# Gathers of the two middle segments issued two per TensorE step from the segment's end, scatters one step ahead

**Profiler page.** The page is one execution under the profiler, slowest core; times in us unless marked ns, Lnnn a source line. Parts: engine busy times, 40 slices in busy tenths (PEclk is TensorE's granted clock), DMA queues, the critical chain, the costliest instruction groups (busy, mean ns, idle before and its releaser), DMA issues.

```text
span 1126.4 us, 25371 instructions
## 1 busy us (share of the span) xinstructions
PE 727.7 (65%) x8523; PEld 610.8 (54%) x8524; DVE 761.7 (68%) x1889; ACT 561.1 (50%) x1197; POOL 509.2 (45%) x704
## 2 busy tenths in 40 slices
PE   0049087895779486967788747668778818926800
PEld 0038086664767386747766536546656707815700
DVE  8987957696669767795759965466556606704797
ACT  7539920394118710592038754335556607704854
POOL 2114234264426543374427667665664271171075
PEclk9999589896989798998889855799999958956955
DMA  7808799927995399909950012113344323322224
GB/s 288 316 5 248 244 385 367 352 98 264 386 347 219 135 374 332 373 10 359 387 235 1 10 65 84 40 48 107 126 120 127 112 56 107 111 69 76 89 78 147
DMA packets 120744, 205.48 MB, mean 182 GB/s; under 512 B 18380, under 2 KB 43480, under 8 KB 119768
## 3 DMA queue, kind: packets, MB, share of 16 engines
q1 hardware_dynamic: 112984, 188.66, 47.4%
q0 software_dynamic: 7680, 15.74, 4.7%
HBM read 167.40 MB, written 36.96 MB: 181 GB/s over the span
## 4 chain that ended last, share of the span: by engine, by line
issue 31%; PE 24%; POOL 20%; DVE 11%; ACT 7%; another core or an unknown queue 5%; DMA 2%; POOLq 1%; SPq 0%; ACTq 0%; DVEq 0%
PE bank L1186 9%; POOL zbuf L612 6%; PE bank L1205 5%; POOL rstd_of L601 4%; POOL toep L685 3%; PE bank L1021 3%; PE bank L999 2%; DVE glu_work L1786 2%; POOL sums L592 1%; DMA toep<-kernels_dram 1%; PE bank L1145 1%; ACT glu_work L958 1%; ACT toep L895 1%; ACT ln_tmp L884 1%
## 5 line engine op out<-in xcount | busy, mean ns | idle before, releaser
L1186 PE MATMUL bank<-toep 128*128 128x256 f16 x1248 | 166.7, 283 | 73.2 <-issue 39.1
L1021 PE MATMUL bank<-zbuf,toep 128*128 128x128 f16 (+3 forms) x3328 | 146.1, 206 | 94.9 <-DVE zbuf L1401 72.3
L1021 PEld LDWEIGHTS bank<-zbuf,toep 128*128 128x128 f16 x3328 | 142.4, 102 | 99.3 <-issue 51.1
L1186 PEld LDWEIGHTS bank<-toep 128*128 (+1 forms) x1248 | 120.3, 101 | 106.1 <-issue 88.9
L612 POOL TENSOR_TENSOR zbuf<-zbuf,w_cur 128x256 f32<-128x256 f32 x120 | 91.2, 761 | 141.0 <-DVE zbuf L1465 141.0
L670 POOL DMA_INDIRECT z_sorted<-toep x120 | 120.0, 1000 | 67.1 <-remote 29.8
L1465 DVE TENSOR_REDUCE zbuf<-bank 128x256 f32<-128x512 f32 x128 | 87.0, 687 | 72.6 <-PE bank L1021 72.6
L1056 PE MATMUL bank<-wo_cur,glu_work 128*128 128x256 f32 x512 | 134.3, 407 | 2.6 <-ACT glu_work L829 2.2
L1786 DVE TENSOR_TENSOR glu_work<-bank,glu_work 128x512 f32<-128x512 f32 x104 | 71.7, 689 | 81.2 <-issue 41.8
L829 ACT ACTIVATE glu_work<-bank,unscale_cur 128x512 f32<-128x512 f32 x64 | 42.8, 668 | 162.9 <-PE bank L1043 162.8
L685 POOL DMA_INDIRECT toep<-y_sorted,toep x64 | 69.9, 1092 | 110.8 <-DMA y_sorted<-toep 91.9
(11 more groups left out here) (269 smaller groups left out, 1500.9 us busy)
## 6 DMA issues: line engine op xcount, KB each, us to landing
toep<-kernels_dram SPq DMA_DIRECT2D x104, 1024.0 KB, 14.0
glu_work<-kernels_dram SPq DMA_DIRECT2D x16, 1024.0 KB, 14.2
toep<-z_sorted SPq DMA_DIRECT2D x88, 128.0 KB
y_sorted<-toep SPq DMA_DIRECT2D x88, 128.0 KB
z_sorted<-ln_tmp SPq DMA_DIRECT2D x3, 3072.0 KB, 23.5
toep_last<-kernels_dram SPq DMA_DIRECT2D x8, 1024.0 KB, 14.1
hres<-in_x SPq DMA_DIRECT2D x1, 4096.0 KB, 13.1
toep<-in_x SPq DMA_DIRECT2D x1, 4096.0 KB, 23.9
```

The costliest lines, as they stand in the source:

```text
L1021: last = MM(dst[:, d * (B // 4):, :], toep_slot(g)[:, c, d * P:(d + 1) * P, k], z_conv[:, 0:QUADS - d * (B // 4), g * GROUP + c].rearrange ...
L1186: last = MM(out[:, piece % 2 * XP:(piece % 2 + 1) * XP], w1_row[:, pw, bass.ds(e + piece * P, P)], xT_s[:, px * XP:(px + 1) * XP], start=( ...
```

**Starting point.**

| | before |
|---|---|
| median of 3 runs | 1132.31 us |
| profiled execution, its own time | 1128.13 us |
| its span | 1126.4 us |
| PE (TensorE) busy | 727.7 us, 65% |
| DVE busy | 761.7 us, 68% |
| ACT busy | 561.1 us, 50% |
| POOL busy | 509.2 us, 45% |
| scatters (line 670) | 120, mean 1000 ns |
| gathers (line 685) | 64 at 1092 ns and 56 at 983 ns |

**Computes.**

```python
gating = x @ router_w.T                       # 8192 tokens x 8 experts
topk_weights, selected_experts = jax.lax.top_k(softmax(gating), 2)
for e in range(8):
    ew = jnp.sum(topk_weights * (selected_experts == e), axis=-1, keepdims=True)
    h = x @ w1[e].T                           # 128 -> 512
    y = h[:, 256:] * silu(h[:, :256]) @ w2[e].T   # 256 -> 128
    out = out + y * ew
x = x + layernorm(out)
```

**Change tried.** The wait in front of each transfer is counted differently. The first 36 scatters wait for two quads more (never more than all 16). Later transfers, from the forty-first on, wait for the step `(d - 36) // 2 - 1` instead of `(d - 36) // 2 - 4`. The gathers of segments 1 and 2 no longer use the running count: their pairs wait for step `DENSE_STEPS + FIRSTS[g] + XTS[g] + 2` and one step more for each pair, which is 60 to 75 for segment 1 and 83 to 98 for segment 2. In the kernel before, their waits were for steps 50 to 65 and 66 to 81.

```diff
+LEAD = 1
...
-            def in_step():
+            def in_step(stored=None):
                 d = transfers[0]
                 transfers[0] += 1
                 if d < 36:
                     if d % 3 == 0:
-                        pool.wait_ge(s_z2T, 4 + d // 3)
-                elif d % 2 == 0 and d >= 46:
-                    pool.wait_ge(s_hid, (d - 36) // 2 - 4)
+                        pool.wait_ge(s_z2T, min(6 + d // 3, QUADS))
+                    return
+                if stored is None:
+                    step, second = (d - 36) // 2 - LEAD, d % 2
+                else:
+                    step, second = stored
+                if 0 < step < STEPS:
+                    if second == 0:
+                        pool.wait_ge(s_hid, step)
...
                 for k in range(2):
                     for t in range(first, first + n):
-                        in_step()
+                        i_g = 2 * (first - SEGMENTS[g][0]) + k * n + t - first
+                        in_step((DENSE_STEPS + FIRSTS[g] + XTS[g] + 2 + i_g // 2, i_g % 2) if 0 < g < SEGS - 1 else None)
                         nc.gpsimd.indirect_dma_start(
```

**Outcome.** The kernel now needs 4.1% less time.

The changed kernel takes 1084.92 us (median of 4 runs, 1082.47 to 1091.16) against 1132.99 us: a ratio of 0.959, 95% interval 0.9544 to 0.9635, or 41 to 52 us faster. The profiled execution was the slowest of the four, 1091.16 us with a span of 1089.4 us, so the two traces stand only 37.0 us apart. The changed kernel's trace also reached its first scatter 4.9 us later than the other (640.54 and 635.68 us), though both programs are the same up to there; behind that point it is 41.9 us shorter, and 6 us of the 48 between the medians have no place in this pair of traces.

The account below looks back on a forecast made before the run. TensorE's steps were taken to set the end, with the last segment's gathers behind them unchanged. The sum was 1132 - 16.5 - 18.3 - 10 - 8 = 1079 us, stated as 1080, range 1062 to 1106 us.

Parts of the forecast that it names:

- The front: Ahead of segment 1's gathers, two bursts of scatters broken up: about 10 us back at the router's quads, 8 at dense steps.
- the tail: Behind the last expert step, the last segment's 32 gathers start only once it is stored; this stretch stays as it is.
- the two segments: Gathers of segments 1 and 2, each spread over 16 steps instead of one burst: 16.5 and 18.3 us saved.
- The step price: A TensorE step with two gathers beside it costs 3.36 us, against 2.22 us with none.
- The first term: At the router's quads, three scatters a quad from the eighth quad on should give back about 10 us.
- the second term: At the first dense steps, four fewer scatters ahead of the third step should give back 8 us.
- free of cost: Scatters held back to later steps: their deadlines lie many steps later, so starting them later costs nothing.
- The strongest rival: In segments 1 and 2, paired gathers fill the queue like a burst: 32 steps at 4.6 us, 1138 us; chance of slower 0.04.

**Why the prediction was right, and where two of its terms missed.**

**The main cause.** POOL issued the gathers of each middle segment one every 1.25 us, 28 in a row in segment 1 and all 32 in segment 2, and in such a burst TensorE hardly issued: 4.8 steps in 45.4 us, where 2.22 us is an undisturbed step. Single matmuls stood apart inside one group of 12, at waits that the profile puts down to no other engine, and for 14.7 us TensorE waited for VectorE, which stood still too. The timeline of the kernel before shows such matmuls, and the one long gap between gathers:

```profile
892.26 0.95 POOL L685 DMA_INDIRECT zbuf<-y_sorted,toep  x1 [26.25 <-DMA y_sorted<-toep]
...
899.54 0.27 PE L1186 MATMUL bank<-toep 128*128 128x256 f16 x1 [0.54 <-issue]
900.95 0.38 PE L1186 MATMUL bank<-toep 128*128 128x256 f16 x2 [1.14 <-issue]
...
926.27 0.94 POOL L685 DMA_INDIRECT zbuf<-y_sorted,toep  x1 [0.30 <-issue]
932.33 1.41 POOL L685 DMA_INDIRECT zbuf<-y_sorted,toep  x1 [5.11 <-remote]
```

The change lets them go mostly in pairs, each waiting for a TensorE step. With this part put alone into the kernel before, it took 1083.96 us against 1125.2 on the same chip (ratio 0.9621); the whole change has 0.959. From the first gather of segment 1 to that of segment 2, which holds 23 steps, the traces of the two kernels have 87.3 and 70.0 us, and from there to that of segment 3, 23 steps again, 90.8 and 68.6. The front, from the first scatter to the first gather of segment 1, is only 2.3 us shorter, and the tail 0.1.

**The time.** I forecast 1080 us; the kernel takes 1084.92. The direction, the part that carries it and the range hold. But of the 52.8 us that I had added up, the traces have 17.3 + 22.2 us in the two segments and 2.3 in the front, 41.8, and the medians are 48.1 us apart; some 6 us lie between the profiled executions and the others and are not placed. The front was put too high by 15.7 us and the segments too low by 4.7, so it is in part luck that the total came within 5 us.

**The step price was right.** I took 3.36 us for a step with two gathers from a stretch of the kernel before; afterwards it was 3.35 in segment 1 and 3.27 in segment 2 (188 matmuls, 15.7 steps, in 51.2 us).

**The two segments were sized a little low.** I had 16.5 and 18.3 us. The traces show 17.3 and 22.2. The term was mis-sized in segment 2 by 3.9 us. I had counted 12 free steps behind the burst at 2.22 us, but the trace of the kernel before has 181 matmuls, 15.1 steps, in the 37.0 us from 1025 us on, 2.45 us a step at 0.92 of the full clock: 2.8 us for 12 steps. The 16 paired steps at 3.27 and not 3.36 us are 1.4 us more.

**The front missed: 18 us forecast, about 3 found.** Ahead of segment 1's gathers I had counted 10 us for the router's quads and 8 us for the first dense steps, and nothing for scatters that start later. The first term was nearly right: holding the first scatters back by two quads cut the distance between quads 10 and 11 from 15.5 to 7.1 us, and the first dense step starts 52.2 to 52.3 us behind the first scatter in the four profiled kernels with that edit, 60.5 to 60.7 us in the four without. But in the kernel before with this edit alone the total did not move (1127.54 against 1125.2 us, ratio 1.001, interval 0.9989 to 1.0031). The same scatters are issued later, at the dense steps: 17 and not 11 between the first and the third, which then stood 24.9 us apart and not 16.6. In the changed kernel, where the later scatters are one step behind TensorE and not four, ten scatters fall there and the distance is 16.5 us, so the second term, 8 us for the dense steps, brought nothing by itself. And the scatters held back for that lead run beside later steps, which I had called free of cost: six transfers are three more steps at 3.36 us (with two transfers each) and not 2.22 (with none), 3.4 us as an estimate from the kernel before. From the third dense step to the first gather of segment 1 the changed kernel takes 185.5 us, and the one before 179.3; the other profiled kernels took 180.2 and 182.0 us with the tighter lead, and 176.3 to 177.7 with the old one. Over the whole front, four profiled runs with the old scatter waits took 253.7 to 256.6 us and three with both new ones 248.9 to 254.3, 3.4 us apart in the mean and overlapping. The reasoning step that failed: that a shortened row of transfers gives back its time. The transfers do not go away, and each must be followed to the place where it runs now.

**The tail was right.** Segment 2's last gather is issued 18.7 us ahead of segment 3's first, and the tail takes 56.0 us as before (56.1).

**The strongest rival** had the pairs keep a queue as full as a burst does, at 4.6 us a step and 1138 us in all; no measured stretch gives that step price, and 32 such steps come to 1137. It was the right worry with the wrong trigger. Groups of eight at the same mean rate took 1113.65 us (ratio 0.9896 to before), so bunching costs by itself: 8.2 to 8.8 us for eight in a row, 1.1 to 1.2 us for a pair over undisturbed steps. Two in a row cost far less, and the paired steps took 3.35 and 3.27 us.

**What a burst does it with.** It is no queue of data. With each gather cut to 64 of its 128 rows the kernel took 1131.96 us against 1130.99, both bursts as long and as starved as before. And in the kernel before nothing piles up: a gather is about 32 packets, and the view of the DMA queues (packets, MB, share of 16 engines) has the packets of four gathers in 5 us, one gather's each 1.25 us, early in the first burst (897 to 902 us) and late in it (917 to 922 us):

```profile
q0 software_dynamic: 127, 0.26, 19.3%
...
q0 software_dynamic: 127, 0.26, 19.5%
```

The last gather of that row is issued at 926.27 us. The view from 927.2 to 929.0 us has its packets, and from 929.0 to 931.3 us, while TensorE still stood, there were none:

```profile
q0 software_dynamic: 33, 0.07, 14.2%
q1 hardware_dynamic: 95, 0.08, 13.2%
```

The Trainium skill, in "Perfetto Trace Analysis" (section DMA Instruction — SWDGE (GPSIMD)), says that the profiler's end of such an instruction is the end of generating descriptors and not of moving data. The trace agrees: 31 of those 33 packets are moved between 927.7 and 928.4 us, behind the record's end at 927.2 us.

With a pause of 0.60 us on POOL between two gathers, with no wait for TensorE, the kernel took 1068.63 us (ratio 0.9437), 2.61 us a step while segment 1's gathers run. So a break on POOL between two gathers is enough, and tying the gathers to TensorE's steps is one way to get some of it. ScalarE and VectorE stand still for long in the burst as well; this is the waits view of before from 897 to 931 us (engine, line, waited for: us in total, times, longest us):

```profile
ACT toep L947 <- remote: 18.5, 1, 18.5
...
ACT glu_work L938 <- remote: 8.9, 1, 8.9
DVE glu_work L1786 <- issue: 8.8, 1, 8.8
PE bank L1205 <- issue: 8.5, 9, 1.7
```

The Trainium skill, in "SBUF — State Buffer" (section SBUF: two separate sides), has GpSimd and VectorE share a pair of ports by an exclusive lock, and says that TensorE and ScalarE wait for nobody there. Here TensorE waits inside its groups of matmuls (8.5 us in nine pieces at the second product), so that lock doesn't explain the burst; ScalarE's two long waits have no releaser in the profile and may be waits for TensorE. What does explain it, instruction supply, delivery of semaphores or something else that POOL holds while it issues gathers in a row, stays open: the profile puts the waits down to "issue" and "remote", and no run tried it. Nor did a run part the pause's length from what fills it.

**What to carry to other kernels.**

Look for stretches where several engines idle on "issue" or "remote" with their inputs ready, and lay POOL's timeline beside them: indirect transfers issued one after another without a gap are suspect, and a pause between them (0.60 us here), or a wait for the consumer's progress, is a cheap thing to try. Count the cost by how many go in a row, not by their mean rate or their bytes. When transfers are moved out of a bad place, price the place where they land before counting the gain.

**What the runs showed of the hardware that was not expected.**

- 32 gathers in a segment of 23 steps cost, over 51.1 us of undisturbed steps: 36.2 and 39.7 us in a burst of 28 or 32 (before), 32.8 and 35.0 in eights, 18.9 and 17.5 in pairs, 9.2 and 9.1 one by one with a pause. The 51.1 us are at the full clock, so what a lower clock costs is in these sums.
- A step from 1.25 to 1.55 us between gathers took the starvation away nearly wholly.
- Halving the rows of a gather changed its issue interval from 1.25 to 1.21 us only, and the kernel's time not at all (1.0016, interval 0.9989 to 1.0043).
- Beside the 32 gathers of the last segment, which also go one after another, VectorE was busy for 47.59 of 55.60 us (changed kernel, 1033.4 to 1089.0 us), so it isn't held up everywhere as it is between the steps. Those gathers were 1.51 us apart in the mean, though with no pause between them; why VectorE runs on was not tried.
